# Reordering the end of the first block's attention on VectorE and ScalarE

## The edit

On VectorE, the last row sums and reciprocals (group 3) go in front of the modulation of the next input; the gated projection of tile 2 and the last division go in front of the rest of the rounding; the statistics of tile 1 go behind it. On ScalarE, the rounding of the next input goes from in front of the last two copies of transposes to the end, behind the last widening and its copy back. TensorE's and GpSimd's programs are as they were, and so is every operation.

```diff
@@ first_attention on VectorE
                 shift(0, 7)
                 divide(0, 2)
                 add_projection(0, 0, 0, 1)
-                modulate_a(1, 0, 1)
-                tile_stats_m(0, 1)
                 row_sums(0, 3)
                 recips(0, 3)
-                rest(1, hi_done_a, lo_done_a)
+                modulate_a(1, 0, 1)
                 add_projection(0, 0, 0, 2)
                 divide(0, 3)
+                rest(1, hi_done_a, lo_done_a)
+                tile_stats_m(0, 1)
                 tile_stats_m(0, 2)
                 variances_m(0, 0)
                 add_projection(0, 0, 0, 3)
@@ first_attention on ScalarE
                 exps(0, 6)
                 exps(0, 7)
-                modulated_hi(1, mod_add_a, hi_done_a)
                 read_probsT(0, 6)
                 read_probsT(0, 7)
                 widen(0, 3)
                 read_spread(0, 3)
+                modulated_hi(1, mod_add_a, hi_done_a)
```

## The program it belongs to

```python
xn = _layernorm(x, g1, be1)
xm = xn * (1.0 + sc_a[:, None, :]) + sh_a[:, None, :]
x = x + gt_a[:, None, :] * _attention(xm, Wqkv, Wproj, bproj)   # causal softmax, 16 heads of 16
xn = _layernorm(x, g2, be2)
xm = xn * (1.0 + sc_m[:, None, :]) + sh_m[:, None, :]
h = jax.nn.gelu(xm @ W1 + b1, approximate=False)
x = x + gt_m[:, None, :] * (h @ W2 + b2)
```

## Baseline

| what | value |
|---|---|
| time, median of 3 runs (lowest to highest) | 835.98 us (835.89 to 836.23) |
| the profiled execution: its own time / its span | 836.75 us / 835.0 us |
| busy share of the span: TensorE, VectorE, ScalarE, GpSimd | 97%, 82%, 62%, 48% |
| share of the chain that ended last: TensorE, VectorE, ScalarE | 73%, 11%, 6% |
| TensorE busy from 53.3 to 58.0 us (4.70 us) | 1.49 us |
| TensorE busy from 60.2 to 71.0 us (10.80 us) | 10.80 us |
| granted TensorE clock, 38 to 40 us and 53 to 55.5 us | 1.00 |
| granted TensorE clock, 56.0 to 62.5 us, in the stretches read | 0.50 |
| granted TensorE clock, 62.5 to 63.0 us / 64.2 to 71.0 us | 0.83 / 1.00 |

### Its profile

The page is one execution under the profiler, slowest core; times in us unless marked ns, Lnnn a source line. Parts: engine busy times, 40 slices in busy tenths (PEclk is TensorE's granted clock), DMA queues, the critical chain, the costliest instruction groups (busy, mean ns, idle before and its releaser), DMA issues.

```text
span 835.0 us, 19961 instructions
## 1 busy us (share of the span) xinstructions
PE 810.6 (97%) x7536; PEld 699.3 (84%) x7536; DVE 681.7 (82%) x1581; ACT 519.4 (62%) x972; POOL 400.3 (48%) x435
## 2 busy tenths in 40 slices
PE   8979999999999999999898999999999999999998
PEld 7858888889888888988777879798988979888877
DVE  6887897988979888897888968888787888878851
ACT  3637648475674857568384584847658484674843
POOL 4442927456382754729457281532616153261605
PEclk9989999999999999999999999999999999999999
DMA  9401040110303003040300301001010100100000
GB/s 310 132 3 50 2 141 1 43 60 2 101 2 103 1 23 82 1 102 1 106 26 2 106 1 55 2 2 55 2 55 2 55 2 2 54 2 26 2 26 26
DMA packets 32975, 36.87 MB, mean 44 GB/s; under 512 B 2224, under 2 KB 30640, under 8 KB 32880
## 3 DMA queue, kind: packets, MB, share of 16 engines
q1 hardware_dynamic: 32880, 35.60, 14.5%
HBM read 27.08 MB, written 8.52 MB: 43 GB/s over the span
## 4 chain that ended last, share of the span: by engine, by line
PE 73%; DVE 11%; ACT 6%; issue 5%; POOL 3%; DMA 2%; SPq 0%; ACTq 0%; DVEq 0%; POOLq 0%
PE bank_l L541 18%; PE bank_l L377 8%; PE bank_t L377 7%; PE bank_o L488 6%; PE bank_s L377 5%; PE bank_t L449 5%; PE bank_s L436 5%; PE bank_o L477 4%; PE bank_o L377 4%; PE bank_o L464 3%; ACT hid_full L1162 3%; PE bank_l L515 2%; DVE tmp_mod L762 2%; PE bank_s L431 2%; DVE row_max L842 2%
## 5 line engine op out<-in xcount | busy, mean ns | idle before, releaser
L1404 POOL TENSOR_TENSOR hid_lo<-hid_full,hid_hi 128x512 fp32r<-128x512 f32 x126 | 160.2, 1301 | 82.6 <-ACT hid_hi L1174 82.6
L541 PE MATMUL bank_l<-w_hi,hid_hi 128*128 128x256 f32 x464 | 137.7, 297 | 0.0
L541 PE MATMUL bank_l<-w_lo,hid_hi 128*128 128x256 f32 x464 | 128.6, 277 | 0.0
L541 PE MATMUL bank_l<-w_hi,hid_lo 128*128 128x256 f32 x464 | 128.6, 277 | 0.0
L1137 ACT ACTIVATE probs<-probs 128x512 f32<-128x512 f32 x128 | 75.5, 626 | 45.1 <-DVE probs L845 45.0
L842 DVE TENSOR_REDUCE row_max<-bank_s 128x8 f32<-128x512 f32 x128 | 87.7, 685 | 10.4 <-PE bank_s L436 9.0
L1142 ACT ACTIVATE probsT<-bank_t 128x512 f32<-128x512 f32 x128 | 69.6, 598 | 42.1 <-PE bank_t L449 42.0
L845 DVE TENSOR_TENSOR probs<-bank_s,row_max 128x512 f32<-128x512 f32 x128 | 88.5, 692 | 4.4
L541 PEld LDWEIGHTS bank_l<-w_hi,hid_hi 128*128 128x128 f32 x464 | 87.3, 188 | 2.0 <-DVE x_attn L897 0.2
L541 PEld LDWEIGHTS bank_l<-w_lo,hid_hi 128*128 128x128 f32 x464 | 87.7, 189 | 0.0
L541 PEld LDWEIGHTS bank_l<-w_hi,hid_lo 128*128 128x128 f32 x464 | 87.1, 188 | 0.0
(11 more groups left out here) (161 smaller groups left out, 2067.8 us busy)
## 6 DMA issues: line engine op xcount, KB each, us to landing
x_in<-in_x SPq DMA_DIRECT2D x8, 512.0 KB, 6.4
gate_a<-gate_table SPq DMA_DIRECT2D x16, 256.0 KB, 4.3
gate_m<-gate_table SPq DMA_DIRECT2D x16, 256.0 KB, 5.1
between_layers<-x_attn SPq DMA_DIRECT2D x8, 512.0 KB, 5.8
x_in<-between_layers SPq DMA_DIRECT2D x8, 512.0 KB, 5.1
out<-x_attn SPq DMA_DIRECT2D x7, 512.0 KB, 3.2
stage<-in_w SPq DMA_DIRECT2D x2, 1024.0 KB, 10.1
early<-in_wada SPq DMA_DIRECT2D x1, 1024.0 KB, 8.1
```

The costliest lines, as they stand in the source:

```text
L541: mm = pe.matmul(bank[:, 0:D], hid[x][:, c, t * P:(t + 1) * P], w2[w][:, c, :], start=(c == x == w == 0), stop=(c == MC - 1 and x == 1))
L1404: pool.tensor_tensor(hid[1][:, c, :], hid_full[:, c % 4, :], hid[0][:, c, :].bitcast(F32), ALU.subtract).then_inc(hid_lo_done, 1)
```

## Timing with the edit

About level: a run takes 0.35% less time than it did.

The change makes the kernel faster by 0.35%: the median of 21 runs is 834.01 us (831.51 to 836.10), beside 836.23 us (834.87 to 839.67) for 21 runs of the kernel before. The ratio is 0.9965 with a 95% interval of 0.9953 to 0.9977, which is 2.9 us, 1.9 to 3.9. The medians lie 2.2 us apart; the ratio gives more because 5 of the 21 runs of the kernel before took 839.2 to 839.7 us and none of the kernel after took more than 836.1.

A forecast was written before the change was run, and what follows sets the result against it. Bound by a chain through several engines, not TensorE alone: 2.0 us from an earlier last projection plus 2.2 us from no half clock make 4.2 us, giving 831.8 us, range 830.8 to 835.2.

The forecast's parts named there:

- The path: End of first block: last transposed-probability copies queue behind ScalarE's rounding, which waits for VectorE's modulation adds; TensorE idles 2.37 us.
- The order: First block's last projection: with sums and reciprocal ahead of the modulation, it starts at about 56.1 instead of 58.07 us, gaining 2.0 us.
- The clock: Last projection and first query products: without a clock fall, 2.04 us halve to 1.0 and 4.02 become 2.81, 2.2 us more.
- The whole: Whole kernel: order and clock gains together give 4.2 us, 831.8 us; held likelier than not.
- the clock falls in the new gap: Idle ahead of the last projection: a fall costs 2.04 and up to 5.62 us; gain shrinks to 0.3 us, 835.7 us.
- stays low under the second products too: Second group of query and key products: half clock makes them 5.62 instead of 2.81 us, 838.4 us; slower overall 0.06.

## Review

### Why the prediction was right, and where its sum differs

The main cause of the outcome: at the end of the first block's attention the new order of VectorE's and ScalarE's instructions lets the last projection start 1.7 us earlier, with the clock at full speed in both kernels, and the half clock that lay over that projection and the products behind it in the old order, worth 2.6 us, is no longer there. All traces, one execution each, counted from the start of VectorE's last subtraction of a score maximum in the block. The stretch ends where the second group of products for the next block's queries and keys starts, in the tile bank_s. The long gap is TensorE's idle time of 2.37 us ahead of the last product with the values, the other gap that of 1.02 us ahead of the last projection. Unread matmuls are added ones whose result nobody reads. One engine's part alone is the new order on that engine and the old one on the other:

| kernel | last projection | products into bank_s | half clock in the stretch |
|---|---|---|---|
| before | 8.14 us | 14.20 us | under the projection and products |
| before, long gap filled with unread matmuls | 7.70 | 13.21 | under the projection and products |
| before, both gaps filled with unread matmuls | 7.70 | 11.59 | none |
| after, first trace | 6.90 | 10.81 | ahead of the copies |
| after, second trace | 5.98 | 9.88 | none |
| after, gap filled with unread matmuls | 6.16 | 10.07 | none |
| VectorE's part alone | 9.58 | 15.27 | under the projection and products |
| ScalarE's part alone | 9.75 | 16.27 | under the projection and products |

1. **The path.** The prediction said that the chain ran from the modulation's adds through ScalarE's rounding, then the last copies of transposes, the product with the values and the last division. It did. Once the copies stand ahead of the rounding, TensorE's wait of 2.37 us for them is gone in both traces of the kernel after.

2. **The order: 2.0 us predicted, 1.7 us measured** (7.70 - 5.98, with the clock full in both). The place was right: the projection was put 6.17 us behind the subtraction (56.1 - 49.93), and the undisturbed trace shows 5.98. The 2.0 us were counted from the 58.07 us of the kernel before, in which 0.44 us was already half clock (8.14 against 7.70 us with both gaps filled). So a part of the clock's term stood in the order's; the sum of the two is not touched by that.

3. **The clock: 2.2 us predicted, 2.6 us measured** (14.20 - 11.59, the old order with and without the half clock), for the same reason. Both terms make 4.2 us predicted and 14.20 - 9.88 = 4.3 us measured in the stretch. The timed executions bear the term out: of 58 of the old kernel on two other chips none had a mean granted clock above 0.996, while the new kernel had 0.998 in 4 of 12 on one of them.

4. **The whole: 4.2 us predicted, 2.9 us measured (1.9 to 3.9), and 2.2 us between the medians.** This is the step that was mis-sized: the sum took the clock as full everywhere else. In the first trace of the kernel after it wasn't: a fall of the clock at 51.8 us, in front of ScalarE's last copies, cost 0.9 us in the stretch (6.90 against 5.98 us to the projection), and one at 454 us cost 1.5 us. The trace of the kernel before has neither; the second trace of the kernel after has neither, and its span is 831.0 us, 4.0 us below the 835.0 us of before. Both traces of the kernel after also have a half clock at 17 to 21 us, ahead of the change, that the trace of the kernel before lacks; the kernel before with its long gap filled with unread matmuls has it too, so it does not need the new order. How often each of these falls comes was not seen, but the mean granted clock of the 21 timed executions of the kernel after is on record: 0.994 in 4 (835.5 to 836.1 us), one of them the first trace, 0.996 in 5 (833.1 to 834.8) and 0.998 in 12 (831.5 to 834.2). So less half clock goes with less time. But the median of 834.01 us is itself an execution at 0.998, and the 12 spread over 2.7 us; that half clock makes up the whole difference is not shown.

5. **The alternatives.** The prediction named two ways to gain less or lose: the clock falls in the new gap, at 835.7 us, or stays low under the second products too, at 838.4 us. Neither came in the two traces: behind idles of 1.02 and 1.77 us ahead of the last projection the granted clock stayed 1.00. The prediction held this for likelier than not and gave no ground for it beyond an idle of 1.60 us that drew no fall, so that part is in some measure luck; the fall that did come in the stretch of the first trace, in front of the copies, it did not consider. Nor does either part of the change alone give the gain: with VectorE's part alone the wait for the copies grows to 3.61 us, with ScalarE's part alone TensorE waits 3.08 us for the division, and the ratios to the kernel before are 1.0022 (0.9994 to 1.0049) and 1.0028 (1.0000 to 1.0056).

In two executions of the same program, the kernel after, the granted clock was 0.50 and 1.00 at 52 to 55 us. The Trainium skill, TensorE: Matmul & The Clock Gate, section "What's actually happening", says that the window of the monitor behind the clock gate is free-running and doesn't begin anew with a kernel, so that the point at which the clock changes varies from run to run. The traces agree in that the point varies; why it does, they don't show.

### What to carry to other kernels

When two engines hand one chain back and forth, look at the order on both before moving anything: here each part alone left TensorE with a longer wait (3.61 us for the copies instead of 2.37, or 3.08 us for the division instead of 1.02), and only both together gained. When a gap in TensorE is narrowed, price it in two terms, the time that its last waiter starts earlier and the half clock behind it, and take a range for the second, since the same gaps may or may not draw a fall. In a small change, count from a common event inside the stretch: the spans of the first pair of traces differ by 1.2 us where the stretch gained 3.4, as half clock elsewhere took the rest.

### What the runs showed of the hardware

The length of an idle time did not tell whether the clock falls. Ahead of the modulation of a later block TensorE idles twice in each of the eight traces, 1.62 to 1.67 and 1.48 us. The clock fell there in three of them and stayed at 1.00 in five. Here are the idles in the trace of the kernel before, where it stayed at 1.00, and then in the first of the kernel after, where it was 0.50 behind the second idle:

```profile
454.62 0.88 PE L363 MATMUL bank_s<-ident,xn 128*128 128x128 f32 x6 [1.66 <-DVE xn L751]
456.97 0.44 PE L363 MATMUL bank_s<-ident,xn 128*128 128x128 f32 x2 [1.48 <-DVE xn L751]
```

```profile
451.95 0.88 PE L363 MATMUL bank_s<-ident,xn 128*128 128x128 f32 x6 [1.67 <-DVE xn L751]
454.30 0.62 PE L363 MATMUL bank_s<-ident,xn 128*128 128x128 f32 x2 [1.48 <-DVE xn L751]
```

With the long gap of the kernel before filled, the clock still fell behind idles of 0.71, 0.81 and 1.02 us, and in the first trace of the kernel after behind 0.45, 0.21 and 0.72 us; behind idles of 0.71 and 1.77 us in its second trace it did not.

One instruction can vary far more between executions than the change is worth: a VectorE copy of 128x256 float32 elements, started at 33.8 to 35.6 us, ahead of the change, took 1.64 to 1.67 us in six traces and 6.29 and 6.99 us in the two others.
